# Layer 2's mixing stage: gate computed first, image sums partly moved into the sampling's last chunk, sigmoid built from the exponential, ReLUs on VectorE

### Which function is being tuned?

```python
def _L1_conv_ref(x, off_w0, off_b0, dw0, db0, off_w1, off_b1, dw1, db1, wg_w1, wg_b1, wg_w2, wg_b2, gp_w1, gp_b1, gp_w2, gp_b2, gp_w3, gp_b3, cr_w, cr_b):
    ...
    s0 = deform_conv(x, conv3x3(x, off_w0, off_b0), dw0, db0)
    s1 = deform_conv(x, conv3x3(x, off_w1, off_b1), dw1, db1)
    cat_pool = jnp.concatenate([s0, s1], axis=1).mean(axis=(2, 3), keepdims=True)
    h = jax.nn.relu(conv1x1(cat_pool, wg_w1, wg_b1))
    wts = jax.nn.softmax(conv1x1(h, wg_w2, wg_b2), axis=1)
    fused = wts[:, 0:1] * s0 + wts[:, 1:2] * s1
    g = x.mean(axis=(2, 3), keepdims=True)
    g = jax.nn.relu(conv1x1(g, gp_w1, gp_b1))
    g = jax.nn.relu(conv1x1(g, gp_w2, gp_b2))
    g = jax.nn.sigmoid(conv1x1(g, gp_w3, gp_b3))
    x_reduced = conv1x1(x, cr_w, cr_b)
    return fused + x_reduced * g
...
x = x + _L1_conv_ref(_gn(x), ...)
```

### What does the change do?

The sums of the first three images are taken by one VectorE reduction while the sampling's last chunk is at work (and, in the other branch of the sampling, in a block of its own, `pool_images`); ScalarE sums only the fourth image. The gate's network goes first and the softmax network behind it. The ReLUs are now an addition and a maximum on VectorE. The sigmoid is 1 / (1 + exp(-z)): an exponential on ScalarE with the negated bias, and an addition and two reciprocals on VectorE, which write the columns that ScalarE copied before. `mixw` is cleared by GpSimd. `diag` is made before `mixw`, and the wait for `crg` stands behind the first matmuls of a chunk.

```diff
--- before.py
+++ after.py
@@ -1630,6 +1630,10 @@
                 if n + 1 < NQ:
                     for t in range(STEPS):
                         weight(n + 1, t)
+                if n == NQ - 1:
+                    v_.wait_ge(S["sc0"], 3 * CPI)
+                    v_.wait_ge(S["sc1"], 3 * CPI)
+                    v_.tensor_reduce(k["small"][:, 0:3], first_images(sc), AX.X, ALU.add)
                 if n >= 0:
                     biased(n)
 
@@ -1656,6 +1660,19 @@
                                    ALU.subtract, ALU.mult).then_inc(S["normed"], 1)
 
 
+def first_images(sc):
+
+    return sc.rearrange("p h n -> p (h n)")[:, 0:3 * PIX].rearrange("p (b n) -> p b n", b=3)
+
+
+def pool_images(nc, k):
+
+    with nc.Block() as block:
+        @block.vector
+        def _(v):
+            v.tensor_reduce(k["small"][:, 0:3], first_images(k["sc"]), AX.X, ALU.add)
+
+
 def chunk_cols(n):
     return bass.ds(n * CH, CH)
 
@@ -1669,11 +1686,13 @@
     ctx, ps = k["ctx"], k["psum"]
     sc, xn, x, st = k["sc"], k["xn"], k["x"], k["small"]
     S = {n: signal(k, "fuse_" + n) for n in
-         ("v", "pe", "act", "steps", "pooled", "mix_ps", "mixed", "diag", "scaled_ps", "scaled", "gsteps")}
+         ("cleared", "v", "pe", "act", "steps", "mix_ps", "mixed", "diag", "scaled_ps", "scaled")}
+    GM, NEGB, G1, G2, MEAN, H8, LG, WIDE_, MIXW = 1, 2, 4, 5, 6, 7, 8, 9, 10
+    POOLED, GATED, EXPED = 1, 2, 3
     pool4, gm = st[:, 0:4], st[:, 4:6]
     h8, lg, wts = st[0:8, 8:12], st[0:4, 12:14], st[0:4, 16:18]
     wide = k["wide"]
-    g1, g2, gate = st[0:32, 20:24], st[0:32, 24:28], st[:, 28:32]
+    g1, g2, gate, negb = st[0:32, 20:24], st[0:32, 24:28], st[:, 28:32], st[:, 18:19]
     mixw = k["mixw"]
     diag = [k["arena"][:, 128 * i:128 * i + 128] for i in range(2)]
     crg = [k["arena"][:, 128 * (2 + i):128 * (2 + i) + 128] for i in range(2)]
@@ -1682,39 +1701,55 @@
     p_mix = [ps[:, 512 * (2 + i):512 * (2 + i) + CH] for i in range(4)]
 
     with nc.Block() as block:
+        @block.gpsimd
+        def _(pool):
+            pool.memset(k["mixw_flat"], 0.0).then_inc(S["cleared"], 1)
+            pool.wait_ge(S["cleared"], 1)
+
         @block.vector
         def _(v):
             step = Chain(v, S["steps"])
-            v.memset(k["mixw_flat"], 0.0)
-            step(v.tensor_reduce(pool4[:, 0:2], sc[:, 0, :].rearrange("p (b n) -> p b n", b=2), AX.X, ALU.add))
-            step(v.tensor_tensor(gm, k["stats"][:, 0:2], k["stats"][:, 10:12], ALU.mult))
-            v.wait_ge(S["pooled"], 2)
+            v.tensor_tensor(gm, k["stats"][:, 0:2], k["stats"][:, 10:12], ALU.mult).then_inc(S["v"], 1)
+            v.tensor_scalar(negb, k["vec"][:, VC["gp_b3"]:VC["gp_b3"] + 1], -1.0, None, ALU.mult).then_inc(S["v"], 1)
+            v.wait_ge(S["pe"], 1)
+            for h in range(2):
+                v.tensor_scalar(g1[:, 2 * h:2 * h + 2], ps[0:32, 512 * (2 + h):512 * (2 + h) + 2], k["gpb1"][:, 0:1], 0.0,
+                                ALU.add, ALU.max).then_inc(S["v"], 1)
+            v.wait_ge(S["pe"], 2)
+            v.tensor_scalar(g2, ps[0:32, 3072:3076], k["gpb2"][:, 0:1], 0.0, ALU.add, ALU.max).then_inc(S["v"], 1)
+            v.wait_ge(S["act"], POOLED)
             v.tensor_scalar(pool4, pool4, 1.0 / PIX, None, ALU.mult).then_inc(S["v"], 1)
-
-            v.wait_ge(S["pe"], 2)
+            v.wait_ge(S["pe"], 4)
+            v.tensor_scalar(h8, ps[0:8, 0:4], k["wgb1"][:, 0:1], 0.0, ALU.add, ALU.max).then_inc(S["v"], 1)
+            v.wait_ge(S["pe"], 5)
             step(v.tensor_tensor(lg, ps[0:4, 2048:2050], k["wgb2"][:, :], ALU.add))
             step(v.tensor_reduce(st[0:4, 14:15], lg, AX.X, ALU.max, negate=True))
             v.tensor_scalar(lg, lg, st[0:4, 14:15], None, ALU.add).then_inc(S["v"], 1)
-            v.wait_ge(S["act"], 2)
+            v.wait_ge(S["act"], GATED)
+            step(v.tensor_scalar(gate, gate, 1.0, None, ALU.add))
+            for h in range(2):
+                own = slice(64 * h, 64 * h + 64)
+                step(v.reciprocal(st[own, 36:38], gate[own, 2 * h:2 * h + 2]))
+            v.wait_ge(S["act"], EXPED)
             step(v.tensor_reduce(st[0:4, 14:15], wts, AX.X, ALU.add))
             step(v.reciprocal(st[0:4, 15:16], st[0:4, 14:15]))
             step(v.tensor_scalar(wts, wts, st[0:4, 15:16], None, ALU.mult))
             v.tensor_copy(wide[:, :].rearrange("b (v c) -> b v c", v=2),
                           wts.unsqueeze(2).to_broadcast([4, 2, C])).then_inc(S["v"], 1)
-            v.wait_ge(S["pe"], 3)
+            for b2 in range(2):
+                v.tensor_scalar(diag[b2], k["ident"][:, :], st[:, 36 + b2:37 + b2], None, ALU.mult).then_inc(S["diag"], 1)
+            step(v.tensor_scalar(st[:, 38:40], st[:, 36:38], k["vec"][:, VC["cr_b"]:VC["cr_b"] + 1], None, ALU.mult))
+            v.wait_ge(S["pe"], 6)
             step(v.tensor_copy(st[:, 32:36], ps[:, 2560:2564]))
+            v.wait_ge(S["cleared"], 1)
             for b in range(NB):
                 h = b // 2
                 last = v.tensor_scalar(mixw[:, b, 64 * h:64 * h + 64], k["stack2"][:, :], st[:, 32 + b:33 + b],
                                        None, ALU.mult)
             last.then_inc(S["v"], 1)
             for b2 in range(2):
-                v.wait_ge(S["gsteps"], 4)
-                v.tensor_scalar(diag[b2], k["ident"][:, :], st[:, 36 + b2:37 + b2], None, ALU.mult).then_inc(S["diag"], 1)
-            for b2 in range(2):
                 v.wait_ge(S["scaled_ps"], b2 + 1)
                 v.tensor_copy(crg[b2], p_crg[b2]).then_inc(S["scaled"], 1)
-            v.wait_ge(S["gsteps"], 5)
             for n in range(2 * CPI):
                 b2, r = divmod(n, CPI)
                 v.wait_ge(S["mix_ps"], n + 1)
@@ -1726,33 +1761,34 @@
 
         @block.tensor
         def _(pe):
-            pe.wait_ge(S["v"], 1)
-            pe.matmul(ps[0:8, 0:4], k["wg1T"][:, :], pool4, start=True, stop=True)
+            pe.wait_ge(S["v"], GM)
             for h in range(2):
                 mm = pe.matmul(ps[0:32, 512 * (2 + h):512 * (2 + h) + 2], k["gp1T"][64 * h:64 * h + 64, :],
                                gm[64 * h:64 * h + 64, :], start=True, stop=True)
             mm.then_inc(S["pe"], 1)
-            pe.wait_ge(S["act"], 1)
+            pe.wait_ge(S["v"], G1)
+            pe.matmul(ps[0:32, 3072:3076], k["gp2T"][:, :], g1, start=True, stop=True).then_inc(S["pe"], 1)
+            pe.wait_ge(S["v"], G2)
+            pe.matmul(ps[:, 3584:3588], k["gp3T"][:, :], g2, start=True, stop=True).then_inc(S["pe"], 1)
+            pe.wait_ge(S["v"], MEAN)
+            pe.matmul(ps[0:8, 0:4], k["wg1T"][:, :], pool4, start=True, stop=True).then_inc(S["pe"], 1)
+            pe.wait_ge(S["v"], H8)
             pe.matmul(ps[0:4, 2048:2050], h8, k["wg2T"][:, :], start=True, stop=True).then_inc(S["pe"], 1)
-            pe.wait_ge(S["v"], 3)
+            pe.wait_ge(S["v"], WIDE_)
             pe.matmul(ps[:, 2560:2564], wide[:, :], k["ident"][0:4, 0:4], start=True, stop=True).then_inc(S["pe"], 1)
-            pe.wait_ge(S["act"], 3)
-            pe.matmul(ps[0:32, 3072:3076], k["gp2T"][:, :], g1, start=True, stop=True).then_inc(S["pe"], 1)
-            pe.wait_ge(S["act"], 4)
-            pe.matmul(ps[:, 3584:3588], k["gp3T"][:, :], g2, start=True, stop=True).then_inc(S["pe"], 1)
             for b2 in range(2):
                 pe.wait_ge(S["diag"], b2 + 1)
                 pe.matmul(p_crg[b2], k["crW"][:, :], diag[b2], start=True, stop=True).then_inc(S["scaled_ps"], 1)
-            pe.wait_ge(S["v"], 4)
+            pe.wait_ge(S["v"], MIXW)
             for n in range(2 * CPI):
                 b2, r = divmod(n, CPI)
-                pe.wait_ge(S["scaled"], b2 + 1)
                 if n >= 4:
                     pe.wait_ge(S["mixed"], n - 3)
                 for h in range(2):
                     own = slice(64 * h, 64 * h + 64)
                     pe.matmul(p_mix[n % 4][own, :], mixw[:, 2 * h + b2, own], sc[:, h, CH * n:CH * n + CH],
                               start=True, stop=False, skip_group_check=True)
+                pe.wait_ge(S["scaled"], b2 + 1)
                 for h in range(2):
                     own = slice(64 * h, 64 * h + 64)
                     mm = pe.matmul(p_mix[n % 4][own, :], crg[b2][:, own], xn[:, CH * n:CH * n + CH],
@@ -1761,33 +1797,12 @@
 
         @block.scalar
         def _(act):
-            for b2 in range(2):
-                act.activation(spare, sc[:, 1, PIX * b2:PIX * b2 + PIX], ACT.Identity, accum_out=pool4[:, 2 + b2:3 + b2])\
-                    .then_inc(S["pooled"], 1)
-                act.wait_ge(S["pooled"], b2 + 1)
-            act.wait_ge(S["pe"], 1)
-            act.activation(g1[:, 0:2], ps[0:32, 1024:1026], ACT.Relu, bias=k["gpb1"][:, 0:1])
-            act.activation(g1[:, 2:4], ps[0:32, 1536:1538], ACT.Relu, bias=k["gpb1"][:, 0:1])
-            act.activation(h8, ps[0:8, 0:4], ACT.Relu, bias=k["wgb1"][:, 0:1]).then_inc(S["act"], 1)
-            act.wait_ge(S["v"], 2)
```

(23 more changed lines are left out.)

### What does the profiler show before the change?

How to read it: one execution, slowest core, us unless ns; L and a number is a source line. 1 busy time by engine, 2 the same in 40 slices (tenths; PEclk the granted TensorE clock), 3 DMA queues, 4 the chain that set the end, 5 groups by cost and what they waited for, 6 DMA issues and landing times. The chain is left out here.

```text
span 1399.3 us, 32342 instructions
## 1 busy us (share of the span) xinstructions
PE 1126.6 (81%) x13632; PEld 579.6 (41%) x13632; DVE 985.3 (70%) x1209; ACT 642.7 (46%) x1094; POOL 702.9 (50%) x550
## 2 busy tenths in 40 slices
PE   2970069978749999999999757699999999999738
PEld 1440067753315555555555434233333333334313
DVE  3779945566978888888888567846666666667633
ACT  1644024353636666666666526034444444445410
POOL 2001011113347777667777503068888888889600
PEclk9985589898959999999999978789999999999869
DMA  4100000001201111111111004000000000002002
GB/s 84 22 1 0 0 2 3 2 10 42 52 29 30 30 30 35 39 30 30 30 30 35 13 0 136 1 1 2 2 2 2 1 1 2 2 1 77 2 18 69
DMA packets 28885, 31.40 MB, mean 22 GB/s; under 512 B 19149, under 2 KB 21774, under 8 KB 27966
## 3 DMA queue, kind: packets, MB, share of 16 engines
q1 hardware_dynamic: 28573, 28.96, 7.9%
q10 hardware_dynamic: 160, 0.30, 0.1%
HBM read 20.91 MB, written 5.35 MB: 19 GB/s over the span
## 5 line engine op out<-in xcount | busy, mean ns | idle before, releaser
L2123 POOL TENSOR_TENSOR arena_sb<-arena_sb 128x768 f32<-128x768 f32 x168 | 323.0, 1922 | 121.7 <-ACT arena_sb L2084 100.7
L2084 ACT ACTIVATE arena_sb<-ps 128x768 f32<-128x768 f32 x216 | 174.9, 811 | 244.0 <-PE ps L2013 241.9
L2138 DVE TENSOR_REDUCE arena_sb<-ps 128x4 f32<-128x1536 f32 x108 | 188.5, 1757 | 130.1 <-PE ps L1980 129.2
L1617 DVE TENSOR_TENSOR arena_sb<-ps,arena_sb 120x768 f32<-120x768 f32 x216 | 206.9, 958 | 10.9 <-DVE arena_sb L1612 0.6
L2013 PE MATMUL ps<-arena_sb 33*64 33x384 f32 x1728 | 187.6, 503 | 11.9 <-ACT arena_sb L2084 5.5
L1645 POOL TENSOR_SCALAR xp_sb<-xp_sb 128x384 f32<-128x384 f32 x92 | 137.4, 1493 | 98.3 <-ACT xp_sb L1557 88.9
L1515 PE MATMUL ps<-arena_sb 120*64 120x216 f32 x1536 | 182.6, 360 | 0.0
L2025 PE MATMUL ps<-arena_sb 64*64 64x384 f32 x1728 | 168.8, 490 | 3.4 <-ACT arena_sb L2091 3.4
L1572 ACT ACTIVATE xp_sb<-ps 128x432 f32<-128x432 f32 x192 | 102.0, 531 | 61.4 <-PE ps L1515 61.3
L1499 PE MATMUL ps<-xn_sb,arena_sb 32*120 32x384 f16 x1728 | 121.0, 354 | 11.3 <-DVE xn_sb L1606 4.3
L1515 PEld LDWEIGHTS ps<-arena_sb 120*64 120x64 f32 x1536 | 93.4, 136 | 69.7 <-issue 27.3
(11 more groups left out here) (240 smaller groups left out, 1539.1 us busy)
## 6 DMA issues: line engine op xcount, KB each, us to landing
arena_sb<-pixel_major SPq DMA_DIRECT2D x96, 120.0 KB, 2.3
pixel_major<-arena_sb SPq DMA_DIRECT2D x24, 108.0 KB
x_sb<-in_x SPq DMA_DIRECT2D x4, 576.0 KB, 8.7
arena_sb<-arena_sb SPq DMA_DIRECT2D x8, 288.0 KB, 5.6
xn_sb<-in_W SPq DMA_DIRECT2D x1, 2304.0 KB, 8.5
arena_sb<-in_W SPq DMA_DIRECT2D x1, 2304.0 KB, 8.2
out_x<-x_sb SPq DMA_DIRECT2D x24, 96.0 KB, 2.2
arena_sb<-arena_sb SPq DMA_DIRECT2D x24, 1.5 KB
```

Source lines behind the costliest of these rows:

```text
L1617: v_.tensor_tensor(bmat[m % 2][:, 2 * CH * t:2 * CH * t + 2 * CH].rearrange("p (e n) -> p e n", e=2), p_y[t % 2], xs[t % 2].rearrange("p ( ...
L2084: act.activation(pt[g % SLOTS].rearrange("p (h n) -> p h n", h=2), p_scores(g), ACT.Exp)\
L2123: pool.tensor_tensor(acc, first, pt[g % SLOTS], ALU.add).then_inc(S["pool_added"], 1)
L2138: v.tensor_reduce(part.rearrange("p (a u j) -> p a u j", a=3, u=NB)[:, a, :, jc], p_m(m), AX.X, ALU.max)\
```

### How fast was the old version?

| what | us |
|---|---|
| time, median of 3 runs (lowest, highest) | 1400.21 (1399.05, 1400.57) |
| time of the profiled execution | 1401.07 |
| its span | 1399.3 |
| TensorE matmuls busy (share of the span) | 1126.6 (81%) |
| VectorE busy | 985.3 (70%) |
| ScalarE busy | 642.7 (46%) |
| GpSimd busy | 702.9 (50%) |
| last matmul of the sampling begins (72 of them in 3.15 us) | 795.03 |
| first small network's matmuls (L1730) begin | 807.71 |
| one small VectorE step of L1695 to L1702 | 0.14 to 0.22 |
| small matmul pairs: L1740, L1742, L1736, L1738 | 0.26, 0.58, 0.19, 0.58 |
| the four one-column copies of the gate on ScalarE, L1786 | 0.88 |
| first addition to x (L1722), last one | 819.28, 833.4 |

### What was predicted before the run?

A serial chain of short steps, with no engine full, was taken to bound the kernel where the change acts. Mixing would start at about 808.5 instead of 816.56, so 1400.2 - 8.0 = 1392.2 us, range 1390.3 to 1394.8.

### Did it help?

New time over old: 0.9960, so close to no change.

The changed kernel took 1394.91 us (median of 20 runs, 1390.79 to 1399.79) and the kernel before 1400.53 us (median of 20 runs beside it). The ratio is 0.9960, 95% interval 0.9951 to 0.9969. That is 5.6 us less (4.3 to 6.9): faster, as forecast, but by 70% of the forecast 8.0 us, and just above the range of 1390.3 to 1394.8. The profiled execution took 1393.19 us, with a span of 1391.4 us.

The account below looks back on a forecast made before the run.

Parts of the forecast that it names:

- What bounds it: End of sampling into mixing: no engine full, a serial chain holds the stage until 816.56; its start at 801.27 stays.
- The three-image sum, off the path: Sampling's last chunk: VectorE's reduction of 6912 columns takes 7.4 us, 789.0 to 796.4, within 9.30 us of idle time.
- The rival that the forecast named, GpSimd and VectorE holding each other up: End of sampling: reduction and GpSimd's passes collide in SBUF, block 14.8 us later, 1407.0 us; slower given 0.02.
- The gate's network done by 804.0: Start of mixing stage: VectorE and TensorE work through the gate's network from about 801.8 to 804.0.
- The table load behind the image sum, done by 804.8: Mixing stage, ScalarE: the one remaining table load follows the image sum (ends about 803.5), lasting to about 804.8.
- The sum of the chain: Stage start to first mixing matmul: from 801.27 to about 808.5 instead of 816.56, 8.0 us less.
- Later stages only shift: Everything behind the first mixing matmul: the 8.0 us gain carries through to the kernel's end.

### Why was the prediction wrong in size and right in direction?

**The main cause.** The change shortens the serial chain of the mixing stage, from ScalarE's first instruction of the stage (called its start below) to the first mixing matmul, from 15.29 to 9.51 us. That is 5.78 us, of which moving the image sums gives 3.33 by itself; 0.99 us is given back in the mixing, and the time fell by 5.6 us (4.3 to 6.9). The forecast had this chain at 7.23 us (808.5 - 801.27) and the whole kernel 8.0 us faster. What was missing in the sum is above all a 2.1 us pause of TensorE, which waits for the next piece of its own program in the middle of the gate's second matmul. The forecast had no term for such a wait. With never-run code made shorter by 36 transposes, so that the code of the stage lies elsewhere, the pause was gone and the chain took 7.30 us.

**What bounds it: right.** The forecast said that a serial chain of short steps holds the stage and that GpSimd's two passes over the normalized input set when it begins. After the change GpSimd takes 16.27 us, where it took 16.28, and the stage begins 0.48 us after it ends, in both kernels.

**The three-image sum, off the path: right.** Forecast 7.4 us in the 9.3 us in which VectorE is idle; measured 7.35 us, ended 1.9 us before VectorE's next work. With the sums moved alone the chain was 3.33 us shorter and the time 1397.15 us against 1401.59. The remaining 2.45 us of the chain come from the rest of the change: the gate first, one table load instead of two, the shorter ReLUs and no copies of the gate. No run takes these apart.

**The rival that the forecast named, GpSimd and VectorE holding each other up: it did not happen.** GpSimd took 16.27 us beside the reduction and 16.28 without it, and the reduction 7.35 us, where the rate of the old one gives 7.4.

**The gate's network done by 804.0: the step that failed.** The forecast let TensorE and VectorE work through it from 801.8 to 804.0 in the times of the kernel before, so that it ended 2.7 us after the start of the stage. It ended 4.68 us after the start. The first matmul group and the first ReLU ran without a stop; then TensorE stood for 2.11 us between the two passes of one matmul, where the source has no wait. Three readings together show what it was:

- The instruction packets, one on the DMA queue q8 and three on q14, begin 0.9 to 1.0 us after the start of the stage in the changed kernel, and the q8 packet of 16 KB (0.02 MB in the view) has landed about 1.3 us before TensorE goes on. What fills this 1.3 us is open.
- With six matmuls, 24 instructions, added to code that never runs, the pause stood in front of the stage's first matmul and ended 3.64 us after the start of the stage, as against 3.63. The chain took 10.33 us.
- With the never-run code made shorter the pause was gone and the chain took 7.30 us, 2.21 less.

In the kernel before, the same packets came at nearly the same place, but the four image sums kept TensorE idle until 6.4 us into the stage, so the wait was hidden. Made shorter there too, the never-run code changed nothing (ratio 1.0011, chain 15.29 us). The Trainium skill, page "Runtime: NRT & Kernel Launch", section "Instruction fetch mechanics", says that the program comes in 16 KiB blocks of 256 instructions, fetched ahead in sequence, and that a taken branch "breaks sequential prefetch". This case's traces agree: the packet has 16 KB, TensorE takes about 248 passes and loads for one, and the pause stands behind the jump over the other branch and moves with the code.

**The table load behind the image sum, done by 804.8: wrong, and small.** The forecast let the one table load that is left on ScalarE follow the image sum. It waited for the gate's last matmul and started 4.76 us after the start of the stage. The source puts two waits ahead of the exponential, and the first instruction behind them is the load, which then carried the wait for the matmul. With the needless one of the two waits removed, the load started 2.23 us after the start, and the chain was 0.54 us shorter with the pause and 0.32 us shorter without it. The load itself took 1.28 us in every trace; the Trainium skill gives 1283 ns in "ScalarE: Activation LUTs", section "What ACT_TABLE_LOAD costs".

**The sum of the chain, put together again.** The measured 9.51, less 2.21 (pause) and 0.32 (load), is 6.98 us, which is what the kernel showed that had both the shorter never-run code and one wait less. The forecast's 7.23 was 0.25 us too long for a stage without the two. The chain's gain fell short of the forecast by 8.06 - 5.78 = 2.28 us, and that is 2.21 + 0.32 - 0.25.

**Later stages only shift: not quite.** The granted clock returned to its full level 4.2 us after the first mixing matmul instead of 2.3, so the mixing with its statistics took 19.90 us for 18.91. All eight traces agree: the later the full level came, from 2.3 us after the first mixing matmul to 5.2, the longer the mixing took, from 18.90 us to 20.37. When it rises is not fixed by the mixing: it came 3.5 us after the crg matmuls began in the kernel before (815.29 to 818.8) and 5.4 us after in the changed one (808.00 to 813.4). The attention layer went the other way: from group norm to group norm it took 499.57 us in the kernel before and 499.54 in its copy with shorter never-run code, and 497.83 in the changed kernel; in the other kernels with the moved sums it took 497.38 to 498.44. The spells of lower clock at its start lie elsewhere in the two kinds, but their total does not go with the time. That cause is open. The time came within 0.1 us of the forecast's range (1394.91 for 1394.8 at most) partly by this gain, which was no part of the forecast; that is luck.

**Also open.** The kernel with the shorter never-run code and one wait less was 12.2 us faster than the kernel before (10.1 to 14.4), where its chain and mixing account for 8.31 - 0.61 = 7.7, and 2.1 more lie in the attention layer: 9.8 us, just short of the interval. Moving the code by itself does not add the rest, as the kernel before did not gain by it. The stretch ahead of the stage ended anywhere from 796.70 to 802.15 in the eight traces, with the same work in it but for where the sums are taken, so that single spans say little about 2 us and the stage's own length says more.

### What carries over to other kernels?

When a change brings an engine's first work in a stage forward, ask what its old idle time hid: look for jumps ahead of the stage and for the instruction packets behind them, and count until when that engine's program may be missing. An "issue" pause is a sign of it only where such a packet lands beside it. Keep the small matmuls right behind a jump over a long branch off the serial chain, or look where never-run code puts them. Put only the waits that are needed ahead of the first use of a new ScalarE function, and check in the trace where its table load stands.

### What did the runs show that was not expected?

- Code that is never run changed the stage by -2.21 us (36 transposes less) and +0.82 us (24 instructions more).
- After the jump TensorE ran eleven matmul passes and weight loads of the stage and then stood still between the two passes of one matmul of the source; with only the sums moved it stood still at the same count, in another matmul. The 16 KB piece of program took from about 1.0 to 2.3 us after the start of the stage, and TensorE went on at 3.6.
- A table load carries a wait when two waits stand ahead of the function that needs it: it started at 804.42 instead of the 801.88 at which ScalarE was free. In the kernel before, with one wait, the exponential's load started at 808.78, before the logits that its exponential waits for were done at 809.62.
- Not every "issue" pause is a wait for the program. In the kernel before, TensorE stood for 3.02 us ahead of L1212 with this mark, but no q8 packet began between 363.7 and 403.4, and the pause ended 0.09 us behind a step of ScalarE:

```profile
378.50 1.08 ACT L1240 ACTIVATE arena_sb<-ps 108x512 f32<-108x512 f32 x2
...
379.67 2.90 PE L1212 MATMUL ps<-arena_sb 64*108 64x384 f32 x8 [3.02 <-issue]
```
